# Causal mask behind the maxima's products, over the diagonal columns, and later waits inside value and score products

**Profiler page.** One profiled execution on the slowest core, in us unless ns is written; L12 is line 12 of the kernel. 1 busy time (PEld: TensorE's weight loads), 2 busy tenths in 40 slices (PEclk: granted clock), 3 DMA queues, 4 the chain that ended last, 5 costly groups with the idle time before them and its releaser, 6 DMA issues. The chain is left out here.

```text
span 2008.7 us, 28187 instructions
## 1 busy us (share of the span) xinstructions
PE 1826.2 (91%) x7976; PEld 1312.0 (65%) x7976; DVE 1323.0 (66%) x3072; ACT 1110.5 (55%) x2101; POOL 898.2 (45%) x754
## 2 busy tenths in 40 slices
PE   6898989899898889988799999899999899997997
PEld 4566666566665566655577877677667666665776
DVE  5676766768767776774486665658657566644665
ACT  3786666677676767767433232365465455564221
POOL 3576646667476665756100000256345345442000
PEclk8899999999999999999899999899999999998999
DMA  2011101111111011101432213000000000003000
GB/s 101 22 34 38 34 28 53 30 39 33 46 39 42 32 31 45 43 28 39 124 83 59 58 49 139 1 2 23 7 18 23 12 12 21 18 18 93 3 21 21
DMA packets 44605, 78.38 MB, mean 39 GB/s; under 512 B 14992, under 2 KB 17680, under 8 KB 43952
## 3 DMA queue, kind: packets, MB, share of 16 engines
q1 hardware_dynamic: 44464, 76.72, 12.5%
HBM read 73.34 MB, written 2.95 MB: 38 GB/s over the span
## 5 line engine op out<-in xcount | busy, mean ns | idle before, releaser
L1464 POOL TENSOR_TENSOR a_probs_l<-a_probs,a_probs_h 128x512 fp32r<-128x512 f32 x320 | 420.5, 1321 | 277.0 <-ACT a_probs L1535 158.9
L1464 POOL TENSOR_TENSOR lent_high<-a_probs,lent_high 128x512 fp32r<-128x512 f32 x160 | 208.5, 1303 | 252.4 <-ACT a_probs L1535 155.1
L1535 ACT ACTIVATE a_probs<-a_score 128x512 f32<-128x512 f32 x480 | 286.1, 596 | 29.3 <-POOL lent_high L1464 26.7
L1533 ACT ACTIVATE a_probs_h<-a_score 128x512 fp32r<-128x512 f32 x320 | 191.9, 600 | 181.6 <-PE a_score L1912 177.7
L578 ACT ACTIVATE f_sg<-f_gate 128x512 f32<-128x512 f32 x88 | 52.7, 599 | 258.6 <-PE f_gate L765 258.6
L1533 ACT ACTIVATE lent_high<-a_score 128x512 fp32r<-128x512 f32 x160 | 96.0, 600 | 150.8 <-PE a_score L1912 149.6
L1544 ACT ACTIVATE a_drow<-a_pv 1x512 f32<-1x512 f32 x192 | 113.2, 590 | 105.0 <-PE a_pv L1925 101.3
L1881 PE MATMUL a_misc<-a_keyh,a_qa 128*128 128x512 f32 (+3 forms) x512 | 157.5, 393 | 7.3 <-DVE a_mcol L1706 4.4
L1912 PE MATMUL a_score<-a_qa,a_keyh 128*128 128x512 f32 x320 | 136.9, 428 | 29.5 <-ACT a_probs L1535 23.6
L1706 DVE CUSTOM_DVE_ANT_0 a_misc<-a_misc,layer_mask_row 128x384 f32<-128x384 f32 (+1 forms) x256 | 153.8, 646 | 14.6 <-PE a_misc L1881 12.2
L1925 PE MATMUL a_pv<-a_probs_h,a_Vh 128*128 128x512 f32 x320 | 149.9, 468 | 8.1 <-POOL a_probs_l L1464 7.4
(11 more groups left out here) (252 smaller groups left out, 4657.1 us busy)
## 6 DMA issues: line engine op xcount, KB each, us to landing
a_rtile<-a_recips SPq DMA_DIRECT2D x120, 128.0 KB, 2.9
f_stage<-in_f_weights SPq DMA_DIRECT2D x22, 384.0 KB, 4.7
a_wq_raw<-in_a_query SPq DMA_DIRECT2D x16, 512.0 KB, 3.6
t_wo<-in_a_out SPq DMA_DIRECT2D x16, 512.0 KB, 3.6
t_wo<-a_recips SPq DMA_DIRECT2D x56, 128.0 KB, 2.9
f_rows<-f_weights_of_experts SPq DMA_DIRECT2D x16, 256.0 KB, 4.0
a_rowsums<-a_drow SPq DMA_DIRECT2D x192, 2.0 KB
t_out<-a_recips SPq DMA_DIRECT2D x4, 512.0 KB, 6.0
```

The costliest lines, as they stand in the source:

```text
L1464: nc.gpsimd.tensor_tensor(probs_l[:, i % 2, :], probs[:, i % WHOLE, :], probs_h[:, i % 3, :].bitcast(F32), ALU.subtract).then_inc(lows_rea ...
L1533: nc.scalar.activation(probs_h[:, i % 3, :], score[i % 2][:], ACT.Exp, scale=scale)
L1535: nc.scalar.activation(probs[:, i % WHOLE, :], score[i % 2][:], ACT.Exp, scale=scale).then_inc(probs_ready, 1)
```

**Old kernel.**

| | before |
|---|---|
| median of three runs | 2008.18 us |
| profiled execution, time / span | 2010.46 / 2008.7 us |
| TensorE busy | 1826.2 us, 91% |
| VectorE, ScalarE, GpSimd busy | 66%, 55%, 45% |
| granted TensorE clock, mean | 0.969 |
| L1877 mask matmul, 128x512 | 144 times, median 390 ns |
| L1711 maxima of a shared bank, VectorE | 144 times, mean 687 ns |
| L1533 and L1535 exponentials, ScalarE | 480 of each, 600 and 596 ns |
| L1464 low parts, GpSimd | 320 at 1321 ns, 160 at 1303 ns |
| TensorE's waits for L1535 | 24.2 us in 23 waits |

**Computes.**

```python
# first attention: 32 query heads, 8 key/value heads of 64
scores = jnp.einsum('bhqd,bhkd->bhqk', q, kf) / jnp.sqrt(jnp.asarray(HD, dt))
scores = jnp.where(causal, scores, jnp.finfo(dt).min)
attn = jax.nn.softmax(scores, axis=-1)
out = jnp.einsum('bhqk,bhkd->bhqd', attn, v)
...
# second attention: 16 heads, one latent key/value shared by all
scores = jnp.einsum('bqhd,bkhd->bhqk', q, k) * scale
scores = jnp.where(mask, scores, jnp.finfo(scores.dtype).min)
attn = jax.nn.softmax(scores, axis=-1)
out = jnp.einsum('bhqk,bkhd->bqhd', attn, v).reshape(B, S, N_HEADS * V_DIM)
```

**Change tried.** In a shared bank the heads' products come first, the first of them opening the bank, and the mask matmul closes it. It writes only the last 128 columns of each head, a strided output of `128 * heads` columns: 512 in tile 0, 256 in tile 1. In pv the order of the terms becomes (Vh, hi), (Vl, hi), (Vh, lo); a new semaphore `probs_high` counts the high exponential, pv waits for it at its start and for GpSimd's low part only ahead of the third term. In a unit the wait for the row of maxima (and, in the first attention, for the copied queries) moves to just ahead of the term that reads it: the second term in the first attention, the fourth in the second.

```diff
+        probs_high = m.sem("probs_high")
...
                         act.wait_ge(score_ready, b * NU + i + 1)
-                        nc.scalar.activation(probs_h[:, i % 3, :], score[i % 2][:], ACT.Exp, scale=scale)
+                        nc.scalar.activation(probs_h[:, i % 3, :], score[i % 2][:], ACT.Exp,
+                                             scale=scale).then_inc(probs_high, 1)
...
                         shared = len(heads) > 1
-                        if shared:
-                            nc.tensor.matmul(misc[i % 4][:], w["identb"][:],
-                                             at(w["mask_row"], 4 * P - n, (0, len(heads)), (1, n)), start=True, stop=False)
                         for c, h in enumerate(heads):
                             kh = keyh[:, 0 if latent else 2 * p + h // HG, 0:n]
                             ins = nc.tensor.matmul(misc[i % 4][:, c * n:(c + 1) * n], qa[:, p % 2, h, q * P:(q + 1) * P],
-                                                   kh, start=not shared, stop=not shared or h == heads[-1])
+                                                   kh, start=c == 0, stop=not shared)
+                        if shared:
+                            ins = nc.tensor.matmul(at(misc[i % 4], n - P, (n, len(heads)), (1, P)), w["identb"][:],
+                                                   at(w["mask_row"], 3 * P, (0, len(heads)), (1, P)), start=False, stop=True)
                         ins.then_inc(misc_ready, 1)
...
                         pe.wait_ge(probs_ready, b * NU + i + 1)
-                        if g == 0 and k == 0:
-                            pe.wait_ge(m_moved[q % 2], moves(b, p, q))
-                            if not latent:
-                                pe.wait_ge(q_moved, (b * NPAIR + p) * TT + q + 1)
...
                         for t, (st, mv) in enumerate(terms):
+                            if g == 0 and k == 0 and t == (3 if latent else 1):
+                                pe.wait_ge(m_moved[q % 2], moves(b, p, q))
+                                if not latent:
+                                    pe.wait_ge(q_moved, (b * NPAIR + p) * TT + q + 1)
                             ins = nc.tensor.matmul(bank[:], st, mv, start=(t == 0), stop=(t == len(terms) - 1))
                         ins.then_inc(score_ready, 1)
...
-                        pe.wait_ge(lows_ready, b * NU + u + 3)
+                        pe.wait_ge(probs_high, b * NU + u + 1)
...
-                        for t, (V, e) in enumerate(((Vh, hi), (Vh, lo), (Vl, hi))):
+                        for t, (V, e) in enumerate(((Vh, hi), (Vl, hi), (Vh, lo))):
+                            if t == 2:
+                                pe.wait_ge(lows_ready, b * NU + u + 3)
```

**Estimate beforehand.** TensorE, busy 91% of the span, was taken to bound the kernel. Masks, 8 us, and waits, 5 and 2 us, made 15 us; less 3 us returned, 12 us faster: 1996 us, between 1986 and 2007.

**Effect.** Run time stayed within half a per cent, down by 0.31%.

The changed kernel takes 2004.28 us, median of 18 runs, beside 2010.92 us, median of 18 runs of the kernel before. The ratio is 0.9969, 95% interval 0.9956 to 0.9982: 6.2 us faster, give or take 2.6. In a second series (17 runs before, 6 after) the ratio is 0.9954 (0.9938 to 0.997), 9.2 us faster, between 6 and 12. The profiled execution of the kernel after took 2002.96 us, its span is 2001.1 us.

A forecast was written before the change was run, and what follows sets the result against it.

The forecast's parts named there:

- 4 us net: Waits in TensorE's queue: 5 us from low parts and 2 us from row maxima, less 3 us expected back.
- TensorE bounds the kernel, so what leaves its queue mostly leaves the time: Whole kernel: TensorE, busy 91% of the span, sets the end time, except where another engine paces the stretch.
- Masks, 8 us: Second-row banks' mask matmuls, 512 to 256 columns: 64 banks give 7.4 us, plus 8 times 0.115 us at batch turns.
- The price per bank: Bank of two 256-column products and a mask, every 0.46 us: half a mask is worth 0.115 us.
- the turns between batches would give only their first bank: At batch turns VectorE's maxima, 687 ns a bank, outlast TensorE's 0.46 us; one bank of each four counts, 0.115 us.
- Waits, 5 and 2 us, less 3 for what comes back: Value products' low-half waits give 5 of 11.2 us, score products' row-maxima waits about 2 of 7.6; 3 us returns.
- I return 3 us: Attention units run closer, needing ScalarE 1.2 us and GpSimd 1.32 us each; TensorE already waits for exponentials; 3 us lost.
- The way to the other side, a wait between matmuls that costs 0.05 us each: In 480 value groups a wait stops early weight loading: 24 us lost, ending at 2020 us; chance of slower 0.07.

**Why the prediction missed by half.**

The forecast was 12 us faster, 1996 us. Measured were 6.2 us, ratio 0.9969; the time of 2004.28 us is inside the range of 1986 to 2007, but the gain is half of what was summed. In a second series of six runs it was 9.2 us, between 6 and 12, so the full 12 us lie at the edge of what that series allows.

**Main cause.** The gain is that of the shorter masks: with them alone the kernel is 5.6 us faster (ratio 0.9972, 0.995 to 0.9995). The finer waits (GpSimd's low part waited for only ahead of the third value product, the row of maxima only ahead of the product that reads it), counted at 4 us net, bring nothing that shows: alone they gave a ratio of 1.0015 (0.9986 to 1.0044), at best 2.8 us faster, and when value products did not wait for GpSimd's low parts at all, except at a batch's end, it was 0.9999 (0.9986 to 1.0012).

**TensorE bounds the kernel, so what leaves its queue mostly leaves the time.** Held for the halved masks within a wide interval, not beyond. With no mask at all over the banks of two heads, 22 us of TensorE's work gone instead of 10, the ratio was 0.9994 (0.9973 to 1.0015). TensorE's recorded waits were then 182.6 us instead of 170.6, and the time at the low clock 138 us instead of 114, which is worth an estimated 4.5 to 8 us. A share of 91% busy did not mean that every microsecond taken away counts.

**Masks, 8 us.** Right as far as the runs can tell. The price per bank, 0.115 us forecast, is 0.10 us in the trace. That the turns between batches would give only their first bank held at the turn that was read: TensorE's work fell by 0.4 us there and the turn by 0.10 us, with VectorE at 0.69 us a bank. The 5.6 us measured hold 8 within their interval, which runs from 1 to 10 us.

**Waits, 5 and 2 us, less 3 for what comes back.** This is the step that failed: 4 us net were counted, and the finer waits alone measured 3 us slower, between 2.8 us faster and 9 us slower. The recorded waits for low parts did fall, from 11.2 to 5.1 us. But a wait in the list of an engine is not a term of the sum unless nothing else would hold the engine a moment later. In the changed kernel the waits for the row of maxima rose from 7.6 to 10.8 us and those for the scaled outputs from 6.2 to 10.6, and all of TensorE's waits together from 170.6 to 172.7 us; part of that rise comes with the shorter masks, which alone bring the waits for the scaled outputs to 9.3 us. The waits for the exponentials did not rise in it (24.2 before, 23.1 after). They did, to 30.8 us, where the waits for low parts were removed altogether. "I return 3 us" had the right sign and was too small, and one loss was no term of it at all: the last feed-forward part, below. How the missing 4 us divide between the two is not measured. In single traces the finer waits alone, and those with no low wait, are 2.4 and 2.6 us ahead of the kernel before when that last part begins, and lose 5.3 and 3.7 us behind it.

**The way to the other side, a wait between matmuls that costs 0.05 us each.** Did not happen: the product behind a met wait starts 0.22 us after the one before it, as any.

**What the forecast did not have.** In the last feed-forward part every kernel with the finer waits gives back part of its lead. When it begins, the whole change is 10.1, 11.1 and 12.4 us ahead in its three traces, about what was forecast; it ends 7.6, 6.9 and 7.5 us ahead. The row in which TensorE restarts there, before:

```profile
1841.62 0.77 PE L765 MATMUL f_gate<-f_xTh,lent_high 128*128 128x512 f32 x1 [3.01 <-issue]
1841.81 0.33 SPq L890 DMA_DIRECT2D a_recips<-t_dcol  x1
1843.23 1.33 SPq L895 DMA_DIRECT2D t_out<-a_recips  x2
```

With the finer waits alone:

```profile
1839.23 0.77 PE L765 MATMUL f_gate<-f_xTh,lent_high 128*128 128x512 f32 x1 [3.79 <-issue]
1839.41 0.33 SPq L890 DMA_DIRECT2D a_recips<-t_dcol  x1
1842.35 1.33 SPq L895 DMA_DIRECT2D t_out<-a_recips  x2
```

The queue of SyncE waits for the small store of L890 before it goes on to the loads of L895. From the one to the other it takes 1.42 us in the three traces without the finer waits (the kernel before, the masks alone, no mask over the banks of two heads), and 2.85 to 3.15 us in all five with them (three of the whole change, the finer waits alone, and no low wait). The loads of weights behind it come late: TensorE's longest wait for `f_hl`, the low part of the hidden values that VectorE makes, in the part is 1.7 to 3.0 us without and 4.2 to 6.9 us with the finer waits. From this row to the end the finer waits alone lose 5.3 us against the kernel before, those with no low wait 3.7, the whole change 2.5, 4.2 and 4.9; the masks alone lose nothing, and no mask over the banks of two heads 1.2. The stretch of 6 us around that store in the kernel before, packets and landing times by the DMA view:

```profile
q1 hardware_dynamic: 466, 0.66, 41.4%
...
f_stage<-in_f_weights SPq DMA_DIRECT2D x3, 384.0 KB, 7.2
...
a_recips<-t_dcol SPq DMA_DIRECT2D x1, 16.0 KB, 1.4
```

and with the finer waits alone:

```profile
q1 hardware_dynamic: 304, 0.34, 21.3%
q8 instruction: 1, 0.02, 1.0%
...
f_stage<-in_f_weights SPq DMA_DIRECT2D x3, 384.0 KB, 9.5
...
a_recips<-t_dcol SPq DMA_DIRECT2D x1, 16.0 KB, 2.9
```

A fetch of instructions (`q8`), 16 KB and 1.0 to 1.3 us by its share of the stretch, falls beside the store, and does so in all five traces with the finer waits and in none of the three without. That the finer waits moved this fetch by lengthening an engine's program, and that the fetch holds up the store, is the likely reason; no run moved the fetch by itself, so it stays open.

**What to carry to other kernels.**

Work taken from the bounding engine is priced by the distance between starts, and counts only while the next engine in line has slack: halving a mask gave 5.6 us, and removing it where it was halved gave no more. Waits in an engine's list are not to be added up as gains: ask which engine would hold it a moment later, and remove the wait altogether in a trial before refining it. A lead read at one point of two traces shows what a whole-span time hides, but only if several executions agree: here it showed a loss at the end of the program, in code that the change does not touch.

**What the runs showed of the hardware.**

- The time at the low clock differs between kernels that differ by a few matmuls: 114 us (29 runs) before, 138 us (12 runs) with no mask over the banks of two heads, 126 us (12 runs) with the finer waits alone, 123 us (6 runs) for the whole change and 115 us for the 17 runs beside it. Within the runs of one kernel each such microsecond goes with 0.33 us of time (65 runs of four kernels).
- The same scaling multiply of VectorE took 1561 ns on average over 60 in the first attention and 1051 ns over 28 in the second, while a multiply of the same shape near the start of each feed-forward part, where GpSimd is not busy at all (0.00 us in 986 to 992 us and in 1846 to 1850 us), took 682 ns. The rows of the kernel after:

```profile
L1746 DVE TENSOR_TENSOR t_out<-t_out,a_rtile 128x512 f32<-128x512 f32 x60 | 93.6, 1561 | 32.1 <-DMA a_rtile<-a_recips 31.4
...
L1746 DVE TENSOR_TENSOR t_out<-t_out,t_wo 128x512 f32<-128x512 f32 x28 | 29.4, 1051 | 32.4 <-DMA t_wo<-a_recips 32.4
...
L704 DVE TENSOR_TENSOR t_out<-t_out 128x512 f32<-128x512 f32 x8 | 5.0, 682 | 0.0
```

  These multiplies feed the output projection, so a shift against GpSimd's subtractions may be why TensorE's waits for `t_out` grew from 6.2 to 10.6 us; this is not shown. The Trainium skill, Trainium Architecture — The Big Picture, What this means for kernel authors, says that VectorE and GpSimd share a port pair under an exclusive lock; the rows agree, though no run isolated it.
- A single 16 KB fetch of instructions beside a small store that a queue waits for went with 1.5 us more for that store: 2.8 to 3.1 us in five traces against 1.4 us in three.
